# Graph network with dense attention: heads 6 and 7 interleaved by tile groups and combined as a pair

### What is the reference?

```python
def _L3_gnn_ref(x, edge_index, Ws, Wb, a_w, a_b):
    v_src, v_tgt = (edge_index[0], edge_index[1])
    outs = []
    for h in range(Ws.shape[0]):                      # 8 heads, 64 columns each
        Wx = x @ Ws[h] + Wb[h]
        s = Wx[v_tgt] @ a_w[h, :d] + Wx[v_src] @ a_w[h, d:] + a_b[h]
        s = jax.nn.leaky_relu(s, negative_slope=0.2)
        alpha = _segment_softmax(s, v_tgt, n)
        outs.append(jax.ops.segment_sum(alpha[:, None] * Wx[v_src], v_tgt, num_segments=n))
    return jnp.stack(outs, axis=1).reshape(n, -1)
...
x = _layernorm(x + _L3_gnn_ref(x, edge_index, ...), axis=-1)
return x
```

### Which lines change?

Heads 6 and 7 no longer follow each other. TensorE computes tiles 0 to 2 of head 6, then the same tiles of head 7, then tiles 3 to 5 of both, then tiles 6 and 7 of both. A group of head 6 and that of head 7 lie in neighbouring banks (1 and 2, 3 and 4, 5 and 6). ScalarE scales both, now the last group of head 7 too. VectorE combines the two heads of a group in single instructions over both (subtract, add, reciprocal, multiply, and an add to the 128 columns of both heads in xcur) and makes the statistics behind them. GpSimd adds heads 0 to 5 only. The order of norms on ScalarE changes too: tiles 0 and 1, the scaling of the last group, then tiles 2 to 5, the last root, tile 6.

```diff
--- before.py
+++ after.py
@@ -95,7 +95,7 @@
 CLOSE_AT = {38: 0, 43: 1, 49: 2, 55: 3, 58: 4}
 LAG = 2
 LAST = H - 1
-SPLIT = 6
+PAIR_BANK = (1, 3, 5)
 STAT_COLS = (0, (LAST - 2) * DH, D)
 W3_BANK = (4, 5, 0, 1, 4, 5, 4, 5)
 UV_BANK = (2, 3, 6, 7, 2, 3, 2, 3)
@@ -167,7 +167,7 @@
         dense_end = NT * H * (DH + 1)
         dense = cfree[:, 0:dense_end].rearrange("p (t h d) -> p t h d", t=NT, h=H)
         comb = cfree[:, dense_end:dense_end + 2 * OW].rearrange("p (q t d) -> p q t d", q=2, t=OS)
-        final = cfree[:, dense_end + 2 * OW:dense_end + 2 * OW + NT * (DH + 1)].rearrange("p (t d) -> p t d", t=NT)
+        pair = cfree[:, dense_end + 2 * OW:dense_end + 2 * OW + 2 * NT * (DH + 1)].rearrange("p (q t d) -> p q t d", q=2, t=NT)
         a0 = y0 + NT * 2 * H * YW
         above = big[:, a0:a0 + AHEAD * N].bitcast(BF16).rearrange("p (b n) -> p b n", b=AHEAD)
 
@@ -458,15 +458,10 @@
 
             pool.wait_ge(S["mode"], 1)
             with pool.If(flag(pool, 2)):
-                def add_head(n, h, t0, t1):
-                    pool.wait_ge(S["att_in"], n + 1)
-                    xs = xcur[:, t0:t1, h * DH:(h + 1) * DH]
-                    pool.tensor_tensor(xs, xs, comb[:, h % 2, t0:t1, 0:DH], ALU.add).then_inc(S["x_added"], 1)
-
                 for h in range(LAST - 1):
-                    add_head(h, h, 0, NT)
-                add_head(LAST - 1, LAST - 1, 0, SPLIT)
-                add_head(LAST, LAST - 1, SPLIT, NT)
+                    pool.wait_ge(S["att_in"], h + 1)
+                    xs = xcur[:, :, h * DH:(h + 1) * DH]
+                    pool.tensor_tensor(xs, xs, comb[:, h % 2, 0:NT, 0:DH], ALU.add).then_inc(S["x_added"], 1)
             with pool.Else():
 
                 pool.wait_ge(S["wx_in"], NT + 2)
@@ -690,8 +685,9 @@
                 act.activation(std[:, 0:1], epsc[:], ACT.Sqrt).then_inc(S["warm"], 1)
 
                 def scaled_sum(h, t):
-                    part = ps[:, 2 + 3 * (h % 2) + t // 3, t % 3 * YW:t % 3 * YW + DH + 1]
-                    out = comb[:, h % 2, t, :] if h < LAST else final[:, t, :]
+                    bank = 2 + 3 * (h % 2) + t // 3 if h < LAST - 1 else PAIR_BANK[t // 3] + h - (LAST - 1)
+                    part = ps[:, bank, t % 3 * YW:t % 3 * YW + DH + 1]
+                    out = comb[:, h % 2, t, :] if h < LAST - 1 else pair[:, h - (LAST - 1), t, :]
                     act.activation(out, part, ACT.Copy, scale=qc[:, h, t:t + 1]).then_inc(S["scaled"], 1)
 
                 def dense_evict(i):
@@ -734,27 +730,25 @@
                 act.wait_ge(S["x_added"], LAST - 3)
                 for t in range(NT):
                     scaled_sum(LAST - 2, t)
-                act.wait_ge(S["head_done"], LAST)
-                act.wait_ge(S["x_added"], LAST - 2)
-                for t in range(SPLIT):
-                    scaled_sum(LAST - 1, t)
-                act.wait_ge(S["head_done"], LAST + 1)
-                for t in range(SPLIT, NT):
-                    scaled_sum(LAST - 1, t)
-                act.wait_ge(S["head_done"], LAST + 2)
-                for t in range(*LAST_BANKS[0]):
-                    scaled_sum(LAST, t)
-                act.wait_ge(S["head_done"], LAST + 3)
-                for t in range(*LAST_BANKS[1]):
-                    scaled_sum(LAST, t)
+                def scaled_sums(b, i):
+                    act.wait_ge(S["head_done"], LAST + 2 * b + i)
+                    for t in range(*LAST_BANKS[b]):
+                        scaled_sum(LAST - 1 + i, t)
+
+                for b in range(2):
+                    scaled_sums(b, 0)
+                    scaled_sums(b, 1)
                 deviations(0)
-                for t in range(*LAST_BANKS[0]):
-                    last_norm(t)
+                last_norm(0)
+                last_norm(1)
+                scaled_sums(2, 0)
+                scaled_sums(2, 1)
                 deviations(1)
+                last_norm(2)
                 last_norm(3)
                 last_norm(4)
+                last_norm(5)
                 deviations(2)
-                last_norm(5)
                 last_norm(6)
             with act.Else():
                 act.wait_ge(S["y_lo"], NT + 2)
@@ -1206,7 +1200,8 @@
                     ins.then_inc(S["head_done"], 1)
 
                 def head_tile(h, t):
-                    o = ps[:, 2 + 3 * (h % 2) + t // 3, t % 3 * YW:(t % 3 + 1) * YW]
+                    bank = 2 + 3 * (h % 2) + t // 3 if h < LAST - 1 else PAIR_BANK[t // 3] + h - (LAST - 1)
+                    o = ps[:, bank, t % 3 * YW:(t % 3 + 1) * YW]
                     for j in range(NT):
                         for v in range(2):
                             ins = mm(o, cz[h % CZ][:, j, t * P:(t + 1) * P], yh[:, j, v, h, :],
@@ -1221,12 +1216,14 @@
                 for h in range(LAST - 1):
                     head(h)
                 pe.wait_ge(S["cz_ready"], LAST * NT)
-                pe.wait_ge(S["comb_ready"], 2 * (LAST - 2))
-                head_part(LAST - 1, 0, SPLIT)
-                head_part(LAST - 1, SPLIT, NT)
-                pe.wait_ge(S["cz_ready"], H * NT)
-                pe.wait_ge(S["comb_ready"], 2 * (LAST - 1))
-                for t0, t1 in LAST_BANKS:
+                pe.wait_ge(S["dense_in"], 2 * NT)
+                for b, (t0, t1) in enumerate(LAST_BANKS):
+                    if b == 2:
+                        pe.wait_ge(S["comb_ready"], 2 * (LAST - 1))
+                    head_part(LAST - 1, t0, t1)
+                    if b == 0:
+                        pe.wait_ge(S["cz_ready"], H * NT)
+                        pe.wait_ge(S["comb_ready"], 2 * (LAST - 2))
                     head_part(LAST, t0, t1)
             with pe.Else():
 
@@ -1709,49 +1706,24 @@
                     part = comb[:, q, 0:NT, 0:DH]
                     tt(part, part, rdf[:, q, 0:NT].unsqueeze(2).broadcast_to([P, NT, DH]), ALU.mult).then_inc(S["att_in"], 1)
 
-                def head_split(n, t0, t1):
-                    h = LAST - 1
-                    b0, b1 = t0 // 3, (t1 + 2) // 3
-                    nb = min(3, t1 - t0)
-                    o = ps[:, 2 + b0:2 + b1, 0:nb * YW].rearrange("p a (b d) -> p a b d", b=nb)
-                    c = comb[:, h % 2, t0:t1, :]
-                    c4 = c.rearrange("p (a b) d -> p a b d", b=nb)
-                    dve.wait_ge(S["head_done"], LAST + n)
-                    dve.wait_ge(S["scaled"], NT + t1)
-                    link(tt(c4, c4, o[:, :, :, DH + 1:YW], ALU.subtract))
-                    link(tt(c, c, dense[:, t0:t1, h, :], ALU.add))
-                    link(dve.reciprocal(rdf[:, 0, t0:t1], c[:, :, DH]))
-                    part = c[:, :, 0:DH]
-                    tt(part, part, rdf[:, 0, t0:t1].unsqueeze(2).broadcast_to([P, t1 - t0, DH]), ALU.mult).then_inc(S["att_in"], 1)
-
-                def last_sum(b):
+                def last_sums(b):
                     t0, t1 = LAST_BANKS[b]
                     n = t1 - t0
-                    o = ps[:, 5 + b, 0:n * YW].rearrange("p (t d) -> p t d", t=n)
-                    c = final[:, t0:t1, :]
-                    dve.wait_ge(S["head_done"], LAST + 2 + b)
-                    if b < 2:
-                        dve.wait_ge(S["scaled"], 2 * NT + t1)
-                        link(tt(c, c, o[:, :, DH + 1:YW], ALU.subtract))
-                        link(tt(c, c, dense[:, t0:t1, LAST, :], ALU.add))
-                    else:
-                        for t in range(t0, t1):
-                            ins = stt(final[:, t, :], o[:, t - t0, 0:DH + 1], qc[:, LAST, t:t + 1], dense[:, t, LAST, :],
-                                      ALU.mult, ALU.add)
-                            if t < t1 - 1:
-                                ins.then_inc(S["last_a"], 1)
-                        link(ins)
-                        dve.wait_ge(S["last_a"], n - 1)
-                        link(tt(c, c, o[:, :, DH + 1:YW], ALU.subtract))
-                    link(dve.reciprocal(rdf[:, 1, t0:t1], c[:, :, DH]))
+                    o = ps[:, PAIR_BANK[b]:PAIR_BANK[b] + 2, 0:n * YW].rearrange("p h (t d) -> p h t d", t=n)
+                    c = pair[:, :, t0:t1, :]
+                    dve.wait_ge(S["head_done"], LAST + 2 * b + 1)
+                    dve.wait_ge(S["scaled"], NT + 2 * t1)
+                    link(tt(c, c, o[:, :, :, DH + 1:YW], ALU.subtract))
                     if b > 0:
                         last_scales(b - 1)
-                    dve.wait_ge(S["x_added"], LAST + (t1 > SPLIT))
+                    link(tt(c, c, dense[:, t0:t1, LAST - 1:H, :].rearrange("p t h d -> p h t d"), ALU.add))
+                    link(dve.reciprocal(rdf[:, :, t0:t1], c[:, :, :, DH]))
+                    part = c[:, :, :, 0:DH]
+                    link(tt(part, part, rdf[:, :, t0:t1].unsqueeze(3).broadcast_to([P, 2, n, DH]), ALU.mult))
+                    xs = xcur[:, t0:t1, (LAST - 1) * DH:D].rearrange("p t (h d) -> p h t d", h=2)
+                    link(tt(xs, xs, part, ALU.add))
```

(13 more changed lines are left out.)

### What did one profiled run look like?

How to read it: one execution, slowest core, us unless ns; L and a number is a source line. 1 busy time by engine, 2 the same in 40 slices (tenths; PEclk the granted TensorE clock), 3 DMA queues, 4 the chain that set the end, 5 groups by cost and what they waited for, 6 DMA issues and landing times.

```text
span 383.1 us, 7752 instructions
## 1 busy us (share of the span) xinstructions
PE 368.6 (96%) x2740; PEld 217.2 (57%) x2740; DVE 277.6 (72%) x615; ACT 235.3 (61%) x402; POOL 100.5 (26%) x91
## 2 busy tenths in 40 slices
PE   8799999999999999999999999999999999999980
PEld 3355585444444444444444444444568889999980
DVE  7799988469976772226755445553995879999994
ACT  8999867678512444222651111478877999999235
POOL 3003000099700477001990000466300000121210
PEclk9999999999999999999999999999999999999996
DMA  5970050032000000000442000133203113110006
GB/s 167 385 234 0 3 204 18 2 124 95 2 0 0 1 2 3 0 2 1 88 91 41 0 0 2 28 79 75 41 0 115 56 55 113 56 57 3 2 3 222
DMA packets 27974, 22.70 MB, mean 59 GB/s; under 512 B 19552, under 2 KB 20768, under 8 KB 27936
## 3 DMA queue, kind: packets, MB, share of 16 engines
q1 hardware_dynamic: 27072, 19.06, 16.8%
q10 hardware_dynamic: 864, 3.15, 2.3%
HBM read 15.87 MB, written 2.13 MB: 47 GB/s over the span
## 4 chain that ended last, share of the span: by engine, by line
PE 88%; DVE 5%; ACT 4%; issue 2%; DVEq 0%; POOL 0%; POOLq 0%
PE ps L807 22%; PE ps L1212 10%; PE ps L1153 8%; PE ps L1054 7%; PE ps L1095 7%; PE ps L1017 7%; PE ps L1008 7%; PE ps L854 6%; PE ps L998 4%; PE ps L983 4%; PE ps L875 3%; ACT cts L518 2%; PE ps L930 1%; PE ps L895 1%; DVE early L1791 1%
## 5 line engine op out<-in xcount | busy, mean ns | idle before, releaser
L807 PE MATMUL ps<-big,xTs 128*128 128x512 f16 x384 | 84.3, 379 | 0.0
L807 PEld LDWEIGHTS ps<-big,xTs 128*128 128x128 f16 (+1 forms) x384 | 37.0, 98 | 43.4
L715 ACT ACTIVATE big<-big,uvt 128x1024 bf16<-128x1024 f32 x55 | 58.9, 1146 | 0.0
L616 ACT ACTIVATE big<-xcur,nmr,rstd (+1 forms) x24 | 19.5, 814 | 33.5 <-DVE nmr L1507 33.5
L447 POOL TENSOR_TENSOR big<-xcur,big x16 | 18.5, 1156 | 60.1 <-ACT xcur L617 59.2
L854 PE MATMUL ps<-big,xTs 128*128 128x512 f32 x64 | 32.6, 606 | 0.0
L464 POOL TENSOR_TENSOR xcur<-xcur,c 128x512 f32<-128x512 f32 (+2 forms) x8 | 8.9, 1107 | 88.1 <-DVE c L1710 83.4
L486 ACT ACTIVATE big<-ps 128x512 f16<-128x512 f32 (+1 forms) x16 | 9.4, 587 | 33.3 <-PE ps L807 30.9
L1153 PE MATMUL ps<-big,cst 128*128 128x260 f16 x256 | 29.8, 275 | 0.0
L1017 PE MATMUL ps<-big,adj 128*128 128x512 f16 x128 | 27.9, 379 | 0.0
L1054 PE MATMUL ps<-cst,big 128*128 128x512 f16 x128 | 27.8, 379 | 0.1
(11 more groups left out here) (233 smaller groups left out, 713.3 us busy)
## 6 DMA issues: line engine op xcount, KB each, us to landing
big<-u_rows ACTq DMA_DIRECT2D x6, 512.0 KB, 3.6
xcur<-in_x SPq DMA_DIRECT2D x1, 2048.0 KB, 16.9
out<-xcur SPq DMA_DIRECT2D x8, 256.0 KB, 2.3
big<-in_W SPq DMA_DIRECT2D x1, 1024.0 KB, 5.9
xTs<-in_xT SPq DMA_DIRECT2D x1, 1024.0 KB, 10.0
big<-in_W3T SPq DMA_DIRECT2D x1, 1024.0 KB, 12.6
xTs<-in_W1T SPq DMA_DIRECT2D x1, 1024.0 KB, 5.3
xTs<-in_wc SPq DMA_DIRECT2D x1, 1024.0 KB, 8.2
```

The lines of the kernel that those rows point to most:

```text
L715: act.activation(above[:, a % AHEAD, :], uf[:, h % 2], ACT.Relu, scale=BIG, bias=vb[:, j, h:h + 1]).then_inc(S["above_in"], 1)
L807: return mm(bank, lhs(k)[a], rhs(k)[b], start=start and k == 0 and n == 0, stop=stop and k == KT - 1 and n == 2)
```

### How long did it take before?

| what | value |
|---|---|
| time, median of 3 runs | 385.28 us (385.11 to 385.52) |
| the profiled execution's own time | 384.96 us |
| its span in the profile | 383.1 us |
| PE busy | 368.6 us (96%) |
| DVE busy | 277.6 us (72%) |
| ACT busy | 235.3 us (61%) |
| POOL busy | 100.5 us (26%) |
| chain that ended last, by engine | PE 88%, DVE 5%, ACT 4%, issue 2% |

### What happened to the run time?

About level: a run takes 0.44% less time than it did.

The changed kernel took 383.63 us (median of 6 runs, 383.31 to 383.98) against 385.29 us before (median of 6 runs, 385.11 to 385.52): 1.66 us less, ratio 0.9956 with a 95% interval of 0.9944 to 0.9967. It is faster by over 0.2%. The profiled execution took 383.57 us, its span is 381.7 us, 1.4 us shorter than before.

What follows compares the result with a forecast made beforehand. It took gapless TensorE to about 372.2 us, then a tail of combining, statistics, norms and stores, as the bound. Terms of 0.15 and 0.35 us less, 0 to 0.15 back, made some 0.4: 384.85 us, range 384.2 to 385.6.

Steps and rivals of the forecast that it cites:

- No new stall on TensorE: At head 7's start on TensorE: masks wanted at about 360.3 instead of 364.8 us are done at 359.45, so no new stall.
- The second group gated by TensorE and ScalarE: VectorE's tail: second group waits for scaling, runs 369.6 to 373.9 us; third ends at 377.2, only 0.15 us sooner.
- The 0.6 us that it put for a combining operation with its gap: VectorE's paired groups: an instruction over 390 elements takes 0.54 us, estimated at 0.6 us with its gap.
- ScalarE's order lets the last norm end at 378.7: ScalarE's tail: tiles 2 to 5 normalised by 377.2 us, root starts there, tile 6 ends at 378.7 instead of 379.2.
- the prediction's 0.35: Term of the sum for ScalarE's new order at the kernel's end: 0.35 us less.
- GpSimd's two additions of head 6 go: In the combining of head 6: GpSimd's adds go, but VectorE's shared work takes their place; no gain in the sum.
- The stores of tiles 7 and 6, ready nearly together: Last stores: tiles 7 and 6 become ready nearly together, giving back 0 to 0.15 us of the gain.
- The strongest way to the other side: VectorE's tail: strided pair instructions a third slower start the third group late, adding 2 us, about 386.8; slower overall given 0.12.

### Why the change is faster, and why the prediction fell short

The kernel went from 385.29 to 383.63 us, ratio 0.9956 (0.9944 to 0.9967), while the prediction said 384.85 (384.2 to 385.6), most likely within 0.2%. The direction was right, the size was not: its terms summed to 0.4 us.

**The main cause.** Tile 5's store has left the crowd of stores at the end. The second group (tiles 3 to 5) is finished earlier, its scales being ready at 374.48 instead of 376.07 us, and that leaves ScalarE time to normalise tile 5 while it waits for the last statistics; tile 5's store is then issued at 376.8 instead of 378.5 us. With tile 5's norm alone put back behind the last root the changed kernel took 384.78 us, 1.15 us more, of the 1.66 us gained in all. With only tile 5's store issued one place later, and no computation moved, it took 384.52 us, 0.89 us more. (In the runs beside these two the kernel before took 385.40 us, not 385.29; counted against that they lose 1.04 and 0.78 us of the gain.) The kernel before without that store took 384.58 us, 0.82 less, with its computation where it was.

**Neither half does it alone.** The kernel before with ScalarE's new order took 385.22 us against 385.35 (0.9996, 0.9987 to 1.0005): its second group is ready so late that the root waits behind tile 5's norm, the last norm ends 0.54 us later, and that takes back most of the 0.77 us gained in the stores. The changed kernel with the two heads combined one after the other, and all else of the change kept, took 386.14 us, slower than before (1.002, 1.001 to 1.0029): the groups of VectorE grow by 0.86 to 0.97 us each. So the interleaved order pays only with the pairing, and ScalarE's order pays only on the changed kernel, where the second group is ready in time.

**Point by point.**

- *No new stall on TensorE, since head 7's masks are done 0.9 us before they are wanted: right.* The masks end at 359.46 us, head 7 begins at 360.29, TensorE ends at 372.24 (372.23 before).
- *The second group gated by TensorE and ScalarE, from 369.6 to 373.9, the third to 377.2, 0.15 us sooner than before: right, a little cautious.* It ran from 369.48 to 373.67 and 376.96, 0.39 us sooner. The 0.6 us that it put for a combining operation with its gap was right (0.58 to 0.60); it had the second group starting 0.12 us too late and lasting 0.11 us too long. The Trainium skill's page VectorE: DVE Perf Modes, section on the TRN2 errata, says that an operation pays a fixed cost each time and gives (N + 151)/0.96 ns for a float32 addition of two tensors; by that an estimate is 564 ns for 390 elements and 360 for 195, and the traces agree for additions of those sizes (0.57 and 0.36 us).
- *ScalarE's order lets the last norm end at 378.7, 0.5 us earlier: right.* It ended at 378.53, 0.69 earlier. Of that, 0.39 us are VectorE's chain and 0.30 us stand against the prediction's 0.35; putting tile 5's norm back between the last root and tile 6's norm took away 0.18 of them.
- *GpSimd's two additions of head 6 go, and VectorE's shared work takes their place, so that nothing is gained by it: no gain from it can be told.* The kernel before without them took 385.26 us against 385.35 (0.9993, 0.9984 to 1.0002), though VectorE's addition beside them fell from 0.93 to 0.29 us.
- *The stores of tiles 7 and 6, ready nearly together, give 0 to 0.15 us back: this step failed, in sign and size.* From the last norm's end to the end of the span it took 3.88 us before and 3.17 after, 0.71 less. The prediction looked at the two stores that come together and not at the third that had left them. Before, three stores were issued within 0.9 us, and the last landed 3.3 us after its issue began; after, two, and it landed after 2.6 us. Across all eight profiles, where tile 5's store is among the last three at 0.3 to 0.8 us intervals this stretch is 3.88 to 4.15 us, and where it is not, 3.11 to 3.23. What the stores wait for is the DMA engines: each store fills all 16 for about 0.7 us, so that three of them issued within 0.9 us queue up. The engines were full until 381.5 us before, 2.3 us behind the last norm, and until 380.5 after, 2.0 us behind it. That is some 0.3 of the 0.71 us. The other 0.4 lie behind the full stretch (1.6 us to the end of the span before, 1.2 after), where few engines are still writing; why these end later after three stores than after two is not shown. The length of the last issue is not the cause: with tile 5's store left out of the kernel before it was still 839 ns (876 with it), and the time fell all the same. The stores of the kernel before landed in the order of their issue, at 381.1, 381.8 and 382.7 us. The Trainium skill's page DMA: Bandwidth & Descriptors, section on queues, rings and completion order, says that SyncE's DMAs share one row of rings and each DMA engine takes their descriptors in ring order; the trace agrees with that order.
- *The strongest way to the other side, the pair's strided instructions slower by a third: it did not happen.* The paired subtraction over 390 elements took 0.54 and 0.56 us, and head 6's own subtraction of that size took 0.54 before.

0.39 us (VectorE's chain), 0.30 us (from the last statistics to the last norm) and 0.71 us (stores) make the 1.4 us between the two profiled spans. The medians differ by 1.66 us. The other 0.26 us are not in these two profiles: the profiled execution of the kernel before took 384.96 us, 0.33 below its median, that of the changed kernel 383.57, 0.06 below. Where in the kernel they lie is not shown.

### What carries over to other kernels?

At the end of a kernel, price the stores as a stream: list when each is issued, and ask of a change which store leaves the crowd, not only when the last one becomes ready. Here a store takes all DMA engines for 0.7 us, and one store out of three moved forward by 1.7 us was worth 0.7 to 0.9 us, as much as all that the computation gained (0.69). And look at what a waiting engine could do in its wait (ScalarE waited 0.88 us for the last statistics when tile 5's norm stood behind the root): whether such a reordering pays depends on when its input is ready, so that it can be worth 1.15 us in one kernel and nothing in its predecessor.

### What did the runs show of the hardware?

A store of 256 KB alone takes 0.33 us to issue and lands 2.0 us after its issue began. Its transfer keeps the core's 16 DMA engines busy for about 0.7 us: three stores filled them from 379.4 to 381.5 us in the kernel before, two from 379.2 to 380.5 in the changed one. Among three in quick sequence the issue takes up to 0.88 us (1.08 in one profile) and the landing up to 3.4 us. Three things about it stay open. A store with a single one ahead of it can be slow too: tile 1's, issued at 372.0 in the changed kernel, took 3.5 us to land, though the engines' full stretch was over by 374. Which of the issues is the long one changes (the last of three before, the middle one with tile 5's store one place later). And with that store left out of the kernel before the last issue was still 839 ns while the landing was 0.5 us quicker. So it is shown that the stretch behind the last norm shortens when the third store leaves. The queue for the DMA engines accounts for some 0.3 of the 0.7 us; the step of a store that gives the rest is not shown.

GpSimd's addition over 128x384 holds back an addition of VectorE over two SBUF operands for as long as it runs: 0.93 us for 130 elements beside it, 0.29 without it. VectorE's subtraction ahead of it, with one operand in PSUM, took 0.28 us either way. The Trainium skill's page SBUF — State Buffer, section on its two separate sides, says that the two engines share a pair of ports under an exclusive lock, which a VectorE operation with two SBUF inputs takes only against a GpSimd operation that reads SBUF; the trace agrees (both instructions take 0.93 us and end within 0.15 us of each other). Here it was worth next to nothing in time (385.26 us without the additions, 385.35 with them), since VectorE would have waited for ScalarE next.
